# One search over 4096 adjacency values at a step's head in place of eight searches over 512

## Chip, cores and metric

The kernel runs on one core of a Trainium2 chip. The metric is device time in microseconds (us), the median of several runs; smaller is better. The median before is 1730.13 us, from three runs between 1729.29 and 1730.58 us.

## What is computed

`x` is 4096 x 512 and `adj` is 4096 x 4096 (sparse, with a filled diagonal), both float32. Two graph layers follow each other, each with a residual:

```python
# layer 0
h = relu(layernorm(x))
q, k, v = h @ Wq + bq, h @ Wk + bk, h @ Wv + bv
a = q @ k.T / sqrt(512) + adj + adj
x = x + softmax(a, axis=-1) @ v
# layer 1
h = relu(layernorm(x))
wh = (h @ weight).reshape(n, 8, 64)
awh_i, awh_j = (wh * linear_i).sum(2), (wh * linear_j).sum(2)
e = leaky_relu(awh_i[:, None, :] + awh_j[None, :, :], 0.2)
e = e + ((1.0 - adj) * -1e10)[:, :, None]
a = softmax(e, axis=1)
x = x + einsum('ijh,jhf->ihf', a, wh)
```

In layer 1 the term with 1e10 outweighs everything else: as long as a row's largest adjacency entry stands clear of the second largest, the softmax is a one-hot at the largest entry, and the layer adds the row `wh[argmax(adj[i])]`. The kernel looks for that argmax and for the gap between the two largest entries of every row. It has a general branch for the case in which the gap is too small, which isn't taken with this data.

## The kernel before

Four engines and one DMA queue work at once: TensorE (PE) multiplies, VectorE (DVE) and ScalarE (ACT) handle the rest on chip, GpSimd (POOL) does small pieces, and SyncE (SP) issues nearly all DMAs in a fixed order. Each engine's program is written out by hand and runs strictly in order; semaphores join them. Every float32 product is made as three float16 products of high and low halves (`split_mm`, L1005, three matmuls for each of four chunks: 12 matmuls of 128 x 512, called a group here).

A first phase of some 215 us prepares the weights, the values `v`, the transposed activations `ht` and the rows' left factors `tb`. Then comes the main phase: `main_phase` (L239) calls `step(tq, ta, tl)` of every engine, 34 times. A tile is 128 rows of the 4096, and there are 32 of them (NT). A step works on three tiles at once: `tq` gets its scores, `ta` (one tile behind) its exponentials and its product with `v`, and `tl` (two tiles behind) its layer-1 part. All but the first two and the last two steps have all three tiles; they are the 30 steps with `tq` = 2 to 31. Within a step, everything goes in eight slices g = 0 to 7 of 512 columns (NB = 8, BW = 512).

TensorE's order in a step (L1062 to L1093): for each g the score group of `tq` into one of four banks (`qk_ps[g % 4]`, L1072; from the fifth on it waits for the eviction four slices back, L1070), then, from g = 2 on, `product(ta, g - 2)` (L1095), which waits for a transposed slice of weights (`pt_in`, L1096). At g = 4, behind product 2, comes the group of `tl` into `wh_ps` (L1086), which waits for `h1t_in` (L1083): the transposed activations of layer 1, brought by a DMA transpose. The last two products end the step, and the next step's scores follow.

VectorE's order in a step (L831 to L909): the head divides the finished product of `tl` and adds the residual into `x1` (L847, waits for the step before to end on TensorE), then takes the layer norm's statistics (L850, L853). Then for each g: `p_low(ta, g)` (L825, the low half of the weights, waits for ScalarE's high half `p_hi`, and releases the DMA transpose of slice g), `max` over 512 adjacency values (L866, waits for the adjacency slice, `adj_in`), `max_index` (L869, shown as a load of eight values and a FIND_INDEX8), the eviction of the scores (L871, waits for TensorE's `qk_done`; it adds the adjacency slice into the scores in place, so the search must come before it) and the row maximum of the slice (L874). After g = 0 comes the normalization of `x1` into `xt` (L883), after g = 2 the low half of layer 1's activations (`h1s`, L887). After the last slice come the shift for the exponentials (L877, L879) and the joining of the eight searches into one index and one gap (L897 to L909). `settle()` is a wait for VectorE's own earlier instructions; `alone()` is a semaphore instruction of the sequencer in front of certain instructions.

ScalarE's order (L612): exponentials and `p_hi` copies of `ta`, slice by slice, one exponential ahead; after the copy of g = 2 the relu of `xt` (L630, waits for L883); at g = 5 the eviction of `wh_ps` (L638).

SyncE's order (L367): for each g the transpose of weights (L346, waits for `p_low` of g) and the load of an adjacency slice for the tile after next (L373); at g = 1 the store of `x1` (L361); at g = 3, behind transpose and load of that slice, the transpose of layer 1's activations (`transpose_h1`, L356, waits for L887).

```python
                    if tl is not None and g == 3:

                        transpose_h1(tl)
```

Of the kernel before, what the change touches and what calls it, by code (L numbers as in the profile page):

```python
# [1 line left out]

# [3 lines left out]
N, D, P = 4096, 512, 128  # L23
# [3 lines left out]
BW = 512  # L27
NB = N // BW
# [45 lines left out]
def build(nc, x, adj, wq, bq, wk, bk, wv, bv, w1, lin_i, lin_j, out):  # L74
    f32, f16 = mybir.dt.float32, mybir.dt.float16
    i32, u32 = mybir.dt.int32, mybir.dt.uint32
    ALU, ACT, AX = mybir.AluOpType, mybir.ActivationFunctionType, mybir.AxisListType
    RMAX = bass.bass_isa.ReduceOp.max
    ds = bass.ds
# [6 lines left out]
    with ExitStack() as ctx:  # L86
        def sb(name, shape, dt):
            return ctx.enter_context(nc.sbuf_tensor(name, shape, dt))

        def sem(name):  # L90
            return ctx.enter_context(nc.semaphore(name))
# [4 lines left out]
        rows = sb("rows", [P, 2, N], f32)  # L96
# [11 lines left out]
        ident = sb("ident", [P, P], f32)  # L108
        aij = sb("aij", [P, NT, 2 * H], f32)
        r_all = sb("r_all", [P, NT], f32)  # L110
        cm = sb("cm", [P, NB, 8], f32)
        ci = sb("ci", [P, NB, 8], u32)
        block_base = sb("block_base", [P, NB], f32)
        cidx = sb("cidx", [P, NB], f32)
        ceq = sb("ceq", [P, NB], f32)
        top = sb("top", [P, 8], f32)
        off2 = sb("off2", [P, 2], f32)
        idxf_all = sb("idxf_all", [P, NT], f32)
        idx16 = sb("idx16", [NT, P], f16)
        pcol = sb("pcol", [P, 1], f32)  # L120
        idx_all = sb("idx_all", [P, NT], u32)
# [81 lines left out]
        adj_in = [[sem(f"adj{p}{g}_in") for g in range(NB)] for p in range(2)]  # L203
# [252 lines left out]
        def _(pool):  # L456
            step_n = Count(pool_step)

            def settle():
# [2 lines left out]

            pool.memset(ident[:, :], 0.0).then_inc(ident_0, 1)
            pool.memset(mhalf[:, :], -0.5)
            pool.iota(block_base[:, :], pattern=[[BW, NB]], base=0, channel_multiplier=0,
                      allow_small_or_imprecise_dtypes=True)
            pool.memset(aij[:, :, :], 0.0).then_inc(aij_zero, 1)
            pool.iota(pcol[:, :], pattern=[[1, 1]], base=0, channel_multiplier=1,
                      allow_small_or_imprecise_dtypes=True).then_inc(consts_ok, 1)
            pool.wait_ge(ident_0, 1)  # L470
            pool.affine_select(out=ident[:, :], in_=ident[:, :], compare_op=ALU.not_equal, fill=1.0,
                               base=0, pattern=[[-1, P]], channel_multiplier=1).then_inc(ident_ok, 1)
# [195 lines left out]
        def _(dve):  # L668
            chain = Count(dve_step)

            def link(ins):

                chain.inc(ins)

            def settle():
                dve.wait_ge(dve_step, chain.now())

            def alone():


                dve.sem_inc(dve_stood, 1)
# [143 lines left out]
            def p_low(ta, g):  # L825
                dve.wait_ge(p_hi, NB * ta.t + g + 1)
                nc.vector.scalar_tensor_tensor(split[:, g % SLOTS, 1], rows[:, ta.par, g * BW:(g + 1) * BW],  # L827
                                               P_UP, split[:, g % SLOTS, 0],
                                               ALU.mult, ALU.subtract).then_inc(p_lo, 1)

            def step(tq, ta, tl):  # L831
                ahead = 2 if tq is None and ta is not None else 0
                for g in range(ahead):
                    p_low(ta, g)
                if tl is not None:

                    dve.wait_ge(exp_done, NB * (tl.t + 1))
                    link(nc.vector.reduce_sum(tot[:, 0:1], sums[:, tl.par], AX.X))
                    settle()
                    link(nc.vector.tensor_scalar(tot[:, 1:2], tot[:, 0:1], P_UP * V_UP, None, op0=ALU.mult))  # L840
                    settle()
                    link(nc.vector.reciprocal(rinv[:, 0:1], tot[:, 1:2]))
                    settle()
                    dve.wait_ge(av_done, NB * (tl.t + 1))
                    dve.wait_ge(xb_ok, tl.t + 1)
                    dve.wait_ge(x1_out, 16 * tl.t)
                    nc.vector.scalar_tensor_tensor(x1[:, :], av_ps[:, :], rinv[:, 0:1], xt[:, tl.par],  # L847
                                                   ALU.mult, ALU.add).then_inc(x1_ok, 1)
                    dve.wait_ge(x1_ok, tl.t + 1)
                    link(nc.vector.bn_stats(stats[:, 0], x1[:, :]))  # L850
                    settle()
                    alone()
                    nc.vector.bn_aggr(mv[:, 0], stats[:, 0]).then_inc(x1_stats, 1)  # L853
                for g in range(NB):
                    if ta is not None and g >= ahead:
                        p_low(ta, g)
                    if ta is not None and tq is None and g == 3:
                        dve.wait_ge(idxt_mm, 1)
                        nc.vector.tensor_scalar(idx16[:, :], idxt_ps[0:NT, 0:P], float((NT - 1) * P), None,
                                                op0=ALU.subtract).then_inc(idx16_ok, 1)  # L860
                    if tq is not None:
                        s = rows[:, tq.par, g * BW:(g + 1) * BW]

                        dve.wait_ge(adj_in[tq.par][g], 16 * (tq.n + 1))
                        alone()
                        link(nc.vector.max(cm[:, g], s))  # L866
                        settle()
                        alone()
                        nc.vector.max_index(ci[:, g], cm[:, g], s)  # L869
                        dve.wait_ge(qk_done, NB * tq.t + g + 1)  # L870
                        nc.vector.scalar_tensor_tensor(s, qk_ps[g % 4][:, :], r_all[:, ds(tq.t, 1)], s,  # L871
                                                       ALU.add, ALU.add).then_inc(s_done, 1)
                        dve.wait_ge(s_done, NB * tq.t + g + 1)
                        link(nc.vector.reduce_max(bmax[:, g:g + 1], s, AX.X))  # L874
                        if g == NB - 1:
                            settle()
                            link(nc.vector.reduce_max(rmax[:, :], bmax[:, :], AX.X))  # L877
                            settle()
                            nc.vector.tensor_scalar(shift[:, tq.par:tq.par + 1], rmax[:, :], -2.0, None,  # L879
                                                    op0=ALU.mult).then_inc(shift_ok, 1)  # L880
                    if tl is not None and g == 0:
                        dve.wait_ge(rstd1_ok, tl.t + 1)
                        nc.vector.tensor_scalar(xt[:, tl.par], x1[:, :], mv[:, 0, 0:1], rstd[:, 0:1],  # L883
                                                op0=ALU.subtract, op1=ALU.mult).then_inc(h1_ok, 1)
                    if tl is not None and g == 2:
                        dve.wait_ge(h1_hi, tl.t + 1)
                        nc.vector.scalar_tensor_tensor(h1s[:, 1], xt[:, tl.par], 0.0, h1s[:, 0],  # L887
                                                       ALU.max, ALU.subtract).then_inc(h1_lo, 1)
                    if tl is not None and g == (5 if tq is not None else NB - 1):
                        dve.wait_ge(wh_mm, tl.t + 1)  # L890
                        nc.vector.tensor_scalar(aij[:, ds(tl.t, 1), :].rearrange("p a n -> p (a n)"),
                                                aij_ps[:, 0:2 * H], 1.0 / W_UP, None, op0=ALU.mult).then_inc(aij_ok, 1)
                if tq is not None:

                    settle()
                    alone()
                    link(nc.vector.max(top[:, :], cm[:, :, :].rearrange("p a b -> p (a b)")))  # L897
                    link(nc.vector.tensor_copy(cidx[:, :], ci[:, :, 0]))
                    settle()
                    nc.vector.tensor_scalar(ceq[:, :], cm[:, :, 0], top[:, 0:1], None, op0=ALU.is_equal)  # L900
                    link(nc.vector.tensor_tensor(cidx[:, :], cidx[:, :], block_base[:, :], ALU.add))
                    link(nc.vector.tensor_scalar(off2[:, :], top[:, 0:2], 1.0, BIG, op0=ALU.subtract, op1=ALU.mult))
                    settle()
                    link(nc.vector.tensor_tensor(cidx[:, :], cidx[:, :], ceq[:, :], ALU.mult))
                    link(nc.vector.tensor_tensor(gap_all[:, ds(tq.t, 1)], off2[:, 0:1], off2[:, 1:2], ALU.subtract))
                    settle()
                    link(nc.vector.reduce_max(idxf_all[:, ds(tq.t, 1)], cidx[:, :], AX.X))
                    settle()
                    link(nc.vector.tensor_copy(idx_all[:, ds(tq.t, 1)], idxf_all[:, ds(tq.t, 1)]))  # L909


            per_step = 4 + 2 * NB + 1 + 8
            dve.wait_ge(wh_zero, 16)

            def all_argmax():
# [267 lines left out]
```

## Time and profile before

| | |
|---|---|
| median of 3 runs | 1730.13 us (1729.29 to 1730.58) |
| span of the profiled execution, first to last instruction | 1725.3 us |
| median less that span | 4.8 us |
| PE / DVE / ACT / POOL busy | 1632.9 / 1189.5 / 425.0 / 182.2 us |

The profile shows one execution; the only time that it gives for it is the span. A row of the timeline is: start, duration, engine, line, operation, what it writes and reads, and in brackets the idle time of the engine in front of it and what ended that. Starts of neighbouring VectorE instructions lie some 0.09 us closer than their durations, since the end of one overlaps the start of the next.

### The profile page before, as it was taken

The page shows a single profiled execution, that of the slowest core. Times are in us where ns is not written, and L with a number is a line of the kernel's source. Part 1 is how long each engine was busy: PE and PEld are TensorE (multiplying, and loading weights), DVE is VectorE, ACT ScalarE, POOL GpSimd, SP SyncE. Part 2 cuts the span into 40 slices and gives each one's busy share as a digit, 9 for nine tenths or more (in the row PEclk, how much of TensorE's full clock was granted, in tenths as well). Part 3 has the DMA queues.
Part 4 walks back from the last instruction along what each step waited for, and adds up shares of the span by engine and source line. Part 5 has one row for each costly group of instructions (what it writes and reads, how often), then busy time and mean ns, then how long its engine had stood idle before and what let it go on. Part 6 is the DMA issues. An engine that isn't in the chain of part 4 may idle for free.

```text
span 1725.3 us, 25036 instructions
## 1 busy us (share of the span) xinstructions
PE 1632.9 (95%) x7817; PEld 741.9 (43%) x7817; DVE 1189.5 (69%) x2509; ACT 425.0 (25%) x942; POOL 182.2 (11%) x197
## 2 busy tenths in 40 slices
PE   6899999999999999999999999999999999999932
PEld 3334444444444444444444444444444444444410
DVE  4988597766777777777777777777777777777422
ACT  2233322222222222222222222222222222222200
POOL 1333300000000000000000000000000000000161
PEclk9999999999999999999999999999999999999966
DMA  6455445555555555555555555555555555553569
GB/s 231 104 134 165 128 136 132 121 117 122 122 125 126 121 124 120 122 123 127 122 122 127 128 128 128 128 128 128 128 122 123 123 126 127 120 122 81 141 181 191
DMA packets 412032, 225.11 MB, mean 130 GB/s; under 512 B 345696, under 2 KB 345696, under 8 KB 411872
## 3 DMA queue, kind: packets, MB, share of 16 engines
q1 hardware_dynamic: 405216, 207.96, 50.4%
q0 software_dynamic: 6784, 16.78, 4.4%
q8 instruction: 14, 0.23, 0.1%
q14 instruction: 18, 0.15, 0.0%
HBM read 107.22 MB, written 33.56 MB: 82 GB/s over the span
## 4 chain that ended last, share of the span: by engine, by line
PE 85%; DVE 7%; issue 3%; POOL 2%; DMA 1%; ACT 0%; SPq 0%; POOLq 0%; DVEq 0%; ACTq 0%
PE bank L1005 84%; POOL ht L522 1%; DVE rows L697 1%; DVE h1t L709 1%; DVE ht L994 1%; DVE stats L686 1%; DVE rows L702 1%; DMA h1t<-h1s 1%; DVE ci L869 0%; DVE cm L866 0%; DVE rows L871 0%; POOL rstd L480 0%; PE bank L1018 0%; DVE wijf L759 0%; PE bank L1155 0%
## 5 line engine op out<-in xcount | busy, mean ns | idle before, releaser
L1005 PE MATMUL bank<-v,work 128*128 128x512 f16 x3072 | 693.9, 379 | 4.6 <-DMA work<-gmat 3.7
L1005 PE MATMUL bank<-ht,tb 128*128 128x512 f16 x3072 | 693.3, 379 | 0.0
L1005 PEld LDWEIGHTS bank<-v,work 128*128 128x128 f16 x3072 | 300.1, 98 | 367.6 <-DMA work<-gmat 5.9
L1005 PEld LDWEIGHTS bank<-ht,tb 128*128 128x128 f16 x3072 | 298.1, 98 | 355.6
L871 DVE SCALAR_TENSOR_TENSOR rows<-bank,r_all,rows 128x512 f32<-128x512 f32 x256 | 189.1, 739 | 205.7 <-PE bank L1005 205.7
L608 ACT ACTIVATE rows<-rows,shift 128x512 f32<-128x512 f32 x256 | 181.5, 709 | 415.7 <-DVE shift L879 415.7
L874 DVE TENSOR_REDUCE bmax<-rows 128x1 f32<-128x512 f32 x256 | 175.6, 686 | 8.9
L827 DVE SCALAR_TENSOR_TENSOR gmat<-rows,gmat 128x512 f16<-128x512 f32 x256 | 175.6, 686 | 5.8 <-ACT gmat L624 5.8
L866 DVE MAX8 cm<-rows 128x8 f32<-128x512 f32 x256 | 175.9, 687 | 0.2 <-DVE r_all L822 0.2
L869 DVE FIND_INDEX8 ci<-cm,rows 128x8 uint32<-128x512 f32 x256 | 175.2, 684 | 0.0
L624 ACT ACTIVATE gmat<-rows 128x512 f16<-128x512 f32 x256 | 154.8, 616 | 12.2 <-DMA work<-gmat 9.1
L638 ACT ACTIVATE whs<-bank 128x512 f32<-128x512 f32 x32 | 19.1, 597 | 395.7 <-PE bank L1005 395.7
L847 DVE SCALAR_TENSOR_TENSOR x<-bank,rinv,xt 128x512 f32<-128x512 f32 x32 | 24.0, 750 | 120.7 <-PE bank L1005 120.7
L1005 PE MATMUL bank<-w1p,h1t 128*128 128x512 f16 x384 | 90.7, 387 | 15.0 <-DMA h1t<-h1s 15.0
L478 POOL TENSOR_SCALAR rstd<-mv 128x1 f32<-128x1 f32 (+1 forms) x40 | 16.9, 423 | 830.1 <-DVE mv L853 777.7
L515 POOL TENSOR_TENSOR xt<-xt,bvb 128x512 f32<-128x512 f32 x32 | 43.4, 1357 | 539.5 <-DMA xt<-in_x_dram 539.5
L1005 PE MATMUL bank<-work,ht 128*128 128x512 f16 x384 | 84.9, 379 | 10.7 <-DVE v L714 7.6
L1005 PE MATMUL bank<-ht,gmat 128*128 (+1 forms) x384 | 84.2, 379 | 0.0
L630 ACT ACTIVATE h1s<-xt 128x512 f16<-128x512 f32 x32 | 20.1, 630 | 246.7 <-DVE xt L883 246.7
L1005 PEld LDWEIGHTS bank<-w1p,h1t 128*128 128x128 f16 x384 | 37.8, 99 | 62.7 <-DMA h1t<-h1s 16.5
L1005 PEld LDWEIGHTS bank<-work,ht 128*128 (+1 forms) x384 | 37.0, 98 | 58.1 <-issue 12.4
L1005 PEld LDWEIGHTS bank<-ht,gmat 128*128 128x128 f16 x384 | 37.6, 98 | 45.3
(96 smaller groups left out, 695.7 us busy)
## 6 DMA issues: line engine op xcount, KB each, us to landing
rows<-in_adj_dram SPq DMA_DIRECT2D x256, 256.0 KB, 3.1
rows<-in_x_dram SPq DMA_DIRECT2D x8, 1024.0 KB, 6.1
tt_scratch<-rows SPq DMA_DIRECT2D x8, 1024.0 KB, 5.0
tb<-tt_scratch SPq DMA_DIRECT2D x32, 256.0 KB, 2.7
xt<-in_x_dram SPq DMA_DIRECT2D x32, 256.0 KB, 3.0
out_dram<-x SPq DMA_DIRECT2D x32, 256.0 KB, 3.3
out_dram<-ht POOLq DMA_DIRECT2D x8, 1024.0 KB, 19.5
wh_scratch<-whs SPq DMA_DIRECT2D x31, 256.0 KB, 3.3
```

Of the source, the lines that this page charges most:

```text
L515: nc.gpsimd.tensor_tensor(xt[:, ta.par], xt[:, ta.par], bvb[:, :], ALU.add).then_inc(xb_ok, 1)
L608: nc.scalar.activation(rows[:, ta.par, g * BW:(g + 1) * BW], rows[:, ta.par, g * BW:(g + 1) * BW], ACT.Exp, scale=2.0, bias=shift[:, ta.pa ...
L624: nc.scalar.activation(split[:, g % SLOTS, 0], rows[:, ta.par, g * BW:(g + 1) * BW], ACT.Copy, scale=P_UP)\
L630: nc.scalar.activation(h1s[:, 0], xt[:, tl.par], ACT.Relu).then_inc(h1_hi, 1)
L638: nc.scalar.activation(whs[:, :], wh_ps[:, :], ACT.Copy, scale=1.0 / W_UP).then_inc(wh_ok, 1)
L827: nc.vector.scalar_tensor_tensor(split[:, g % SLOTS, 1], rows[:, ta.par, g * BW:(g + 1) * BW], P_UP, split[:, g % SLOTS, 0], ALU.mult, ALU ...
L847: nc.vector.scalar_tensor_tensor(x1[:, :], av_ps[:, :], rinv[:, 0:1], xt[:, tl.par], ALU.mult, ALU.add).then_inc(x1_ok, 1)
L866: link(nc.vector.max(cm[:, g], s))
L869: nc.vector.max_index(ci[:, g], cm[:, g], s)
L871: nc.vector.scalar_tensor_tensor(s, qk_ps[g % 4][:, :], r_all[:, ds(tq.t, 1)], s, ALU.add, ALU.add).then_inc(s_done, 1)
L874: link(nc.vector.reduce_max(bmax[:, g:g + 1], s, AX.X))
L1005: ins = nc.tensor.matmul(dst, a, b, start=first and n == 0 and m == 0, stop=last and n == len(cs) - 1 and m == 2)
```

## The change

Between the head and the slices, VectorE takes one `max` over all 4096 adjacency values of the row tile and one `max_index` over the same values. The eight searches, the iota `block_base` and the joining of the eight results go away. Where a step has both `tq` and `ta`, `p_low` of slices 0 and 1 moves to the step's beginning and that of slice 2 between the two searches. The programs of SyncE, ScalarE and TensorE aren't touched.

```diff
-        cm = sb("cm", [P, NB, 8], f32)
-        ci = sb("ci", [P, NB, 8], u32)
-        block_base = sb("block_base", [P, NB], f32)
-        cidx = sb("cidx", [P, NB], f32)
-        ceq = sb("ceq", [P, NB], f32)
+        ci = sb("ci", [P, 8], u32)
...
-            pool.iota(block_base[:, :], pattern=[[BW, NB]], base=0, channel_multiplier=0,
-                      allow_small_or_imprecise_dtypes=True)
...
             def step(tq, ta, tl):
-                ahead = 2 if tq is None and ta is not None else 0
-                for g in range(ahead):
+                ahead = 0 if ta is None else 3 if tq is not None else 2
+                for g in range(min(ahead, 2)):
                     p_low(ta, g)
                 if tl is not None:
...
                     nc.vector.bn_aggr(mv[:, 0], stats[:, 0]).then_inc(x1_stats, 1)
+                if tq is not None:
+
+                    row = rows[:, tq.par]
+                    for g in range(NB):
+                        dve.wait_ge(adj_in[tq.par][g], 16 * (tq.n + 1))
+                        alone()
+                    link(nc.vector.max(top[:, :], row))
+                    for g in range(2, ahead):
+                        p_low(ta, g)
+                    settle()
+                    alone()
+                    link(nc.vector.max_index(ci[:, :], top[:, :], row))
+                    settle()
                 for g in range(NB):
                     if ta is not None and g >= ahead:
                         p_low(ta, g)
...
                     if tq is not None:
                         s = rows[:, tq.par, g * BW:(g + 1) * BW]
 
-                        dve.wait_ge(adj_in[tq.par][g], 16 * (tq.n + 1))
-                        alone()
-                        link(nc.vector.max(cm[:, g], s))
-                        settle()
-                        alone()
-                        nc.vector.max_index(ci[:, g], cm[:, g], s)
                         dve.wait_ge(qk_done, NB * tq.t + g + 1)
...
                     settle()
-                    alone()
-                    link(nc.vector.max(top[:, :], cm[:, :, :].rearrange("p a b -> p (a b)")))
-                    link(nc.vector.tensor_copy(cidx[:, :], ci[:, :, 0]))
-                    settle()
-                    nc.vector.tensor_scalar(ceq[:, :], cm[:, :, 0], top[:, 0:1], None, op0=ALU.is_equal)
-                    link(nc.vector.tensor_tensor(cidx[:, :], cidx[:, :], block_base[:, :], ALU.add))
+                    link(nc.vector.tensor_copy(idx_all[:, ds(tq.t, 1)], ci[:, 0:1]))
+                    link(nc.vector.tensor_copy(idxf_all[:, ds(tq.t, 1)], ci[:, 0:1]))
                     link(nc.vector.tensor_scalar(off2[:, :], top[:, 0:2], 1.0, BIG, op0=ALU.subtract, op1=ALU.mult))
                     settle()
-                    link(nc.vector.tensor_tensor(cidx[:, :], cidx[:, :], ceq[:, :], ALU.mult))
                     link(nc.vector.tensor_tensor(gap_all[:, ds(tq.t, 1)], off2[:, 0:1], off2[:, 1:2], ALU.subtract))
-                    settle()
-                    link(nc.vector.reduce_max(idxf_all[:, ds(tq.t, 1)], cidx[:, :], AX.X))
-                    settle()
-                    link(nc.vector.tensor_copy(idx_all[:, ds(tq.t, 1)], idxf_all[:, ds(tq.t, 1)]))
-
-
-            per_step = 4 + 2 * NB + 1 + 8
+
+
+            per_step = 4 + NB + 7
```

## Rows read from the trace of the kernel before

**Rows 1.** The page, busy time of the engines and share of the span.

```profile
PE 1632.9 (95%) x7817; PEld 741.9 (43%) x7817; DVE 1189.5 (69%) x2509; ACT 425.0 (25%) x942; POOL 182.2 (11%) x197
```

**Rows 2.** The chain that ended last: start, length, work.

```profile
390.20 1220.79 PE bank L1005 x5952
```

**Rows 3.** Windows, one whole step: length, busy per engine, clock, DMA share, GB/s.

```profile
813.19:857.52 44.33, 44.33 (x218) 20.25 (x216) 31.42 (x68) 11.23 (x26) 2.52 (x3) 1.00 0.53 124
```

**Rows 4.** Groups of VectorE's instructions in that step: busy, mean ns | idle before.

```profile
L871 DVE SCALAR_TENSOR_TENSOR rows<-bank,r_all,rows 128x512 f32<-128x512 f32 x8 | 5.9, 739 | 6.7 <-PE bank L1005 6.7
L866 DVE MAX8 cm<-rows 128x8 f32<-128x512 f32 x8 | 5.5, 687 | 0.0
...
L869 DVE FIND_INDEX8 ci<-cm,rows 128x8 uint32<-128x512 f32 x8 | 5.5, 685 | 0.0
...
L897 DVE MAX8 top<-cm 128x8 f32<-128x64 f32 x1 | 0.2, 228 | 0.0
```

**Rows 5.** Timeline of VectorE, a step's shift and the next step's head.

```profile
806.76 0.16 DVE L877 TENSOR_REDUCE rmax<-bmax 128x1 f32<-128x8 f32 x1
806.95 0.15 DVE L879 TENSOR_SCALAR shift<-rmax 128x1 f32<-128x1 f32 x1
...
813.19 0.75 DVE L847 SCALAR_TENSOR_TENSOR x<-bank,rinv,xt 128x512 f32<-128x512 f32 x1 [3.65 <-PE bank L1005]
...
814.82 0.18 DVE L853 BATCH_NORM_AGGREGATE mv<-stats 128x2 f32<-128x6 f32 x1 [0.15 <-DVE stats L850]
814.94 0.69 DVE L827 SCALAR_TENSOR_TENSOR gmat<-rows,gmat 128x512 f16<-128x512 f32 x1
815.55 0.69 DVE L866 MAX8 cm<-rows 128x8 f32<-128x512 f32 x1
816.38 0.09 DVE L869 MATCH_VALUE_LOAD ci<-cm,rows 128x8 f32 x1
816.46 0.69 DVE L869 FIND_INDEX8 ci<-cm,rows 128x8 uint32<-128x512 f32 x1
817.06 0.73 DVE L871 SCALAR_TENSOR_TENSOR rows<-bank,r_all,rows 128x512 f32<-128x512 f32 x1
...
826.45 0.68 DVE L827 SCALAR_TENSOR_TENSOR gmat<-rows,gmat 128x512 f16<-128x512 f32 x1
```

**Rows 6.** Timeline of SyncE's DMA issues in that step.

```profile
827.31 1.24 SPq L346 DMA_TRANSPOSE work<-gmat  x1
828.75 0.42 SPq L373 DMA_DIRECT2D rows<-in_adj_dram  x1
829.36 1.24 SPq L356 DMA_TRANSPOSE h1t<-h1s  x1
...
848.07 0.43 SPq L373 DMA_DIRECT2D rows<-in_adj_dram  x1
```

**Rows 7.** Line L356 from 520 to 800 us, seven transposes: issue to landing.

```profile
DMA to landing us min/median/max: 3.3/3.5/3.8
```

**Rows 8.** Timeline of TensorE: score group of slice 4, then layer 1's group.

```profile
828.36 2.75 PE L1005 MATMUL bank<-ht,tb 128*128 128x512 f16 x12
...
833.54 2.75 PE L1005 MATMUL bank<-w1p,h1t 128*128 128x512 f16 x12
```

**Rows 9.** Timeline of ScalarE: copy of slice 1, relu, copy of slice 3.

```profile
809.79 0.61 ACT L624 ACTIVATE gmat<-rows 128x512 f16<-128x512 f32 x1
...
819.08 0.63 ACT L630 ACTIVATE h1s<-xt 128x512 f16<-128x512 f32 x1 [7.46 <-DVE xt L883]
...
820.33 0.61 ACT L624 ACTIVATE gmat<-rows 128x512 f16<-128x512 f32 x1
```

**Rows 10.** Timeline of TensorE: the first product, and two layer-1 groups.

```profile
246.37 2.76 PE L1005 MATMUL bank<-v,work 128*128 128x512 f16 x12 [2.14 <-DMA work<-gmat]
...
390.20 2.76 PE L1005 MATMUL bank<-w1p,h1t 128*128 128x512 f16 x12 [0.61 <-DMA h1t<-h1s]
...
1652.06 5.30 PE L1005 MATMUL bank<-w1p,h1t 128*128 128x512 f16 x12 [12.92 <-DMA h1t<-h1s]
```

## The prediction

> **What bounds the kernel now.** Start with the busy shares: PE 95%, DVE 69% [rows 1]. An average over stages decides nothing, so the chain of waits comes next: from 390.20 us on, 1220.79 us without a break are TensorE's matmuls, 5952 of them [rows 2]. One step of that stretch, from one residual eviction to the next, is the test: TensorE is busy for 44.33 us of 44.33, VectorE for 31.42 [rows 3]. VectorE stands for 6.7 us before score evictions [rows 4] and 3.65 us before the residual [rows 5], both times for TensorE. So in the 30 full steps TensorE never waits: work taken from VectorE buys nothing there, and work moved forward on VectorE costs nothing until something TensorE needs comes late. The question is how much room each such thing has. I count t from the residual's start (813.19) [rows 5].
>
> The tightest is layer 1's group, which needs the transposed activations. Its path in rows: p_low of slice 3 on VectorE at t = 13.26 (826.45) [rows 5]; then on SyncE the transpose of slice 3, an adjacency load, and only then the layer-1 transpose at t = 16.17 (829.36) [rows 6]; 3.5 us to landing [rows 7], so t = 19.67; TensorE takes the group at t = 20.35 (833.54) [rows 8]. **The room is 20.35 - 19.67 = 0.68 us.** The low half of the activations (L887) stands just ahead of that p_low, so whatever delays VectorE between the head and slice 3 goes through both.
>
> **What the change removes in front of that p_low.** The p_low of slices 0 and 1, 0.61 us each from start to start (814.94 to 815.55): 1.22. Three searches (slices 0, 1 and 2), each 1.51 from 815.55 to 817.06 [rows 5]: 4.53. Sum 5.75 us.
>
> **What it adds there.**
> - The long MAX8. No row has one. From 64 to 512 values it goes from 228 to 687 ns [rows 4], 1.025 ns a value, so 4096 values take 0.687 + 3584 x 0.001025 = 4.36 us. Ends: 0.69 (as if length were free) and 8 x 0.687 = 5.5 (as if nothing were saved). I take the line through the two rows, since both are the same operation on the same engine. From start to start 0.09 less: 4.27.
> - The long FIND_INDEX8: 685 ns at 512 values [rows 4], as long as MAX8 there; I take the same line and ends: 4.36, plus 0.03 for the settle behind it, which is the gap from L877's end to L879 (806.92 to 806.95) [rows 5]: 4.39. Its load of eight values: 0.08 (816.38 to 816.46) [rows 5]. The p_low of slice 2 stays in the path; lying between the searches it covers MAX8's own settle.
> - Eight waits for adjacency slices and eight semaphore instructions in front of MAX8. The slices have long landed: the last is issued at 848.07 [rows 6], 9.5 us before the next residual (813.19 + 44.33 = 857.52) [rows 3]. Behind this wait stands VectorE's whole step, but it is met on arrival. The sequencer's own time is not free: with a settle and one semaphore instruction the gap is 0.15 (before L853), with a settle alone 0.03, so 0.12 each, eight times 0.96, of which some 0.15 hide under L853 (0.18 long) [rows 5]. I take 0.8; ends 0 (all hidden, as one such pair is before every MAX8 now) and 1.3 (register arithmetic besides).
>
> Sum 4.27 + 0.08 + 4.39 + 0.8 = 9.54. **Net delay of p_low 3: 9.54 - 5.75 = 3.79 us.** It starts at t = 17.05, the layer-1 transpose is issued at 19.96 and lands at 23.46: **3.11 us after TensorE wants it, in every full step.** TensorE's program is in order and has nothing to put in the hole; the head of the next step hangs on TensorE's last product, so the delay neither shrinks nor piles up.
>
> **What stays covered.** Score eviction 0 moves to t = 1.75 + 0.8 + 4.27 + 0.61 + 0.08 + 4.39 = 11.90 and is over by 12.65; the fifth score group wants its bank at t = 15.17 (828.36) [rows 8], 2.5 us later. If the searches took the 5.5 each of the far end, eviction 0 would end near 14.9, still in time. Eviction 0 starts 8.03 later than now (817.06, t = 3.87) [rows 5], and with it the relu behind L883 moves from t = 5.89 to 13.9 [rows 9]; ScalarE's copy for slice 3 comes 1.25 + 0.61 after the relu's start [rows 9], so p_hi 3 is there at 15.8, 1.3 before p_low 3. The p_lows 0 and 1 now wait at the step's beginning: the copy of slice 1 ends at 810.40 [rows 9], so they are through by 811.1 and the three small divisions by 811.7, 1.5 us before the residual; their two transposes and loads go out earlier on SyncE, which then stands at the store of x1 as before. GpSimd loses one iota of the first phase. Behind the last slice, nine small instructions become four; VectorE waits there, so nothing is gained.
>
> **The edges.** In step 0 the search is in the path that ends in TensorE's wait of 2.14 us for the first product [rows 10]. With the search in front, evictions follow TensorE; but the first comes 9 us after the start, and the fourth bank runs out. Between 0 and 2.14 I take a gain of 1.0. The step of the last tile has no adjacency load in front of its layer-1 transpose, which is worth 0.61 (828.75 to 829.36) [rows 6].
>
> **Sum.** 30 x 3.11 = 93.3; less 1.0, less 0.6, less 0.6 for a step whose group already waits 0.61 at 390 us [rows 10]: **+91 us**. The profiled span becomes 1725.3 + 91 = 1816.3; the runs' median lies 4.8 above the span, which gives **1821 us**.
>
> **A rule that says otherwise.** Per step VectorE loses 8 x (0.687 + 0.685 + 0.09) = 11.7 us of searches and gains 4.36 + 4.36 + 0.09 = 8.8, some 2.9 us less, 93 us over 32 steps. If its busy time were the bound, the time would fall toward 1637 us; the 10.3 us for which it waits on TensorE in a step [rows 4, 5] say that it isn't. The Trainium skill, VectorE: DVE Perf Modes, Rules for kernel authors, advises to minimize the number of chained VectorE instructions; by that rule alone this change is right, and the instruction count does fall.
>
> **Rivals.**
> 1. *Not slower.* The room of 0.68 us swallows the delay. It does so if the net delay is under 0.68, that is if both long searches together take under 4.27 + 4.39 - 3.11 = 5.5 us, 0.68 ns a value, against 1.025 in the rows. For it: no row has a long one. Against it: MAX8's two lengths lie on a line with a positive foot. Time: 1729 to 1731. Chance 0.05.
> 2. *Faster*, VectorE being the bound somewhere that I don't see. The full steps leave nothing, and step 0 and 390 hold under 3 us together. Time: 1726 at best without the unseen. Chance 0.04.
> 3. *The clock falls as well.* TensorE now rests some 3 us in each step. After a wait of 2.14 us a group of 12 took 2.76 us [rows 10], as in the full steps at a granted clock of 1.00 [rows 3, 8], that is 2.4 GHz; after 12.92 us it took 5.30 [rows 10], the lower level of 1.2 GHz. A rest of 3.1 us is nearer to the first. If one group a step ran at the lower level: 30 x 2.55 = 77 more, 1898 us. Chance 0.06. The Trainium skill, TensorE: Matmul & The Clock Gate, HAM oscillation, tells of a kernel that lost its clock again in every turn of a loop to DMA waits.
> 4. *A smaller hole.* Cheap waits and a quick transpose together with a cheaper FIND_INDEX8 leave under 1.8 us a step: 1734 to 1780 us. Chance 0.05.
>
> **How the numbers follow.** The forecast has 0.80. Its low end: the waits hidden (-0.8) and the landing at 3.3 less a little for a queue that is emptier by then (-0.4), 1.9 a step, 57 - 2 = 55, 1785 us. Its high end: 1.3 for the waits (+0.5), landing 3.8 (+0.3), 3.9 a step, 117 - 2 = 115, 1845 us. A FIND_INDEX8 a little off the line either way adds some 5 us at both ends: 1780 to 1850. The far end of 5.5 us a search (1914) gets no weight, with two rows for the slope. Faster by over 0.2% (3.5 us, about what can be told from no change) has 0.04, within it 0.05, slower 0.80 + 0.06 + 0.05 = 0.91.
>
> **What would show it.** In the profile after: a wait of TensorE for the layer-1 transpose in each of 30 steps, some 3.1 us, about 93 in all, and a step of 47.4 us; MAX8 and FIND_INDEX8 of 128x4096 near 4.36 us each; a gap near 0.8 in front of MAX8; no wait of TensorE for score evictions in full steps; clock 1.00 in them. The prediction is wrong if TensorE's chain is unbroken, if the long searches are off the line, or if the wait shows up at another group.

## The result and the profile after

The change makes the kernel slower: 1881.96 us median (1876.48 to 1884.71, four runs) against 1729.71 us, a ratio of 1.088 with a 95% interval of 1.0866 to 1.0894. The forecast was slower by 91 us, 1821 us with a range of 1780 to 1850; measured are 152 us more. The direction was right and the size was not. The profiled execution, the fastest of the four, took 1876.48 us with a span of 1874.7 us, 149.4 us more than the span before.

VectorE's part of the change did what it says. From the page of the kernel after, the busy times and VectorE's two searches:

```profile
PE 1678.6 (90%) x7817; PEld 749.1 (40%) x7817; DVE 1105.1 (59%) x1677; ACT 421.5 (22%) x942; POOL 171.0 (9%) x196
...
L837 DVE MAX8 top<-rows 128x8 f32<-128x4096 f32 x32 | 141.7, 4428 | 25.1 <-issue 24.2
L842 DVE FIND_INDEX8 ci<-top,rows 128x8 uint32<-128x4096 f32 x32 | 141.4, 4419 | 0.0
```

VectorE has 832 instructions less than in [rows 1] and is busy for 84 us less. A search pass costs 4.43 and 4.42 us, and 24.2 us of idle time with no releaser stand in front of the long MAX8, in 31 of 32 cases. All that is on an engine that doesn't bound. What TensorE waits for in the whole kernel is in its table of waits (us in total, times, longest):

```profile
PE bank L980 <- DMA h1t<-h1s: 118.2, 32, 12.8
```

Before the change the two last tiles and one step near 390 us made up this wait; the same row read 15.0 us in 3 waits. Now all 30 full steps have it. One step, VectorE first (start, duration; t = 0 is 872.90):

```profile
872.90 0.75 DVE L824 SCALAR_TENSOR_TENSOR x<-bank,rinv,xt 128x512 f32<-128x512 f32 x1 [1.61 <-PE bank L980]
...
875.55 4.43 DVE L837 MAX8 top<-rows 128x8 f32<-128x4096 f32 x1 [0.83 <-issue]
879.90 0.67 DVE L804 SCALAR_TENSOR_TENSOR gmat<-rows,gmat 128x512 f16<-128x512 f32 x1
880.49 0.08 DVE L842 MATCH_VALUE_LOAD ci<-top,rows 128x8 f32 x1
880.56 4.42 DVE L842 FIND_INDEX8 ci<-top,rows 128x8 uint32<-128x4096 f32 x1
885.23 0.75 DVE L855 SCALAR_TENSOR_TENSOR rows<-bank,r_all,rows 128x512 f32<-128x512 f32 x1 [0.25 <-DVE ci L842]
...
890.43 0.68 DVE L804 SCALAR_TENSOR_TENSOR gmat<-rows,gmat 128x512 f16<-128x512 f32 x1
```

SyncE's issues in the same step:

```profile
891.29 1.25 SPq L325 DMA_TRANSPOSE work<-gmat  x1
892.74 0.42 SPq L352 DMA_DIRECT2D rows<-in_adj_dram  x1
893.35 1.24 SPq L335 DMA_TRANSPOSE h1t<-h1s  x1
```

And TensorE:

```profile
890.66 2.75 PE L980 MATMUL bank<-v,work 128*128 128x512 f16 x12
896.84 4.03 PE L980 MATMUL bank<-w1p,h1t 128*128 128x512 f16 x12 [3.42 <-DMA h1t<-h1s]
900.66 0.51 PE L980 MATMUL bank<-wij,h1t 128*128 128x16 f16 x12
```

The p_low of slice 3 starts at t = 17.53, where [rows 5] have 13.26; the layer-1 transpose is issued at t = 20.45 instead of 16.17 [rows 6]; TensorE, which is through with product 2 at 893.25 (890.66 + 2.59, the pitch of a group), stands until 896.84: a hole of 3.59 us. Then comes what the forecast left out: the group of 12 matmuls takes 3.82 us to the next instruction's start where it took 2.59. The windows of the step before show why (length, busy of PE, PEld, DVE, ACT, POOL, then the granted clock, DMA share, GB/s):

```profile
844.00:847.50 3.50, 0.00 (x0) 0.00 (x0) 1.51 (x3) 0.00 (x0) 0.00 (x0) 0.93 0.96 225
847.50:851.50 4.00, 4.00 (x12) 1.50 (x13) 0.00 (x0) 0.00 (x0) 1.26 (x1) 0.64 1.14 242
851.50:856.00 4.50, 4.50 (x33) 2.24 (x32) 1.36 (x3) 2.33 (x5) 0.00 (x0) 1.00 0.08 28
```

TensorE rests in the first stretch; in the second, the group runs at a granted clock of 0.64 on average, part of it at the lower level of 1.2 GHz; from the third on it is 1.00 again, 2.4 GHz.

Of the 30 groups, 24 run slowed (4.0 to 5.3 us), 6 at 2.76. All 32 groups of layer 1 together, before and then after (count, busy, mean ns, idle before):

```profile
L1005 PE MATMUL bank<-w1p,h1t 128*128 128x512 f16 x384 | 90.7, 387 | 15.0 <-DMA h1t<-h1s 15.0
L980 PE MATMUL bank<-w1p,h1t 128*128 128x512 f16 x384 | 129.1, 506 | 118.2 <-DMA h1t<-h1s 118.2
```

Sum over the kernel, from rows: TensorE's idle time before the 30 groups is 103.9 us, 0.6 was there before; the groups are busy for 129.1 us in place of 90.7, +38.4; the idle times that rows show are some 0.15 us shorter than the hole from start to start (3.42 against 3.59 here), 30 x 0.15 = 4.5; the score groups behind carry 2.0 more (695.3 against 693.3 us busy). Together 148.2 of the span's 149.4 us.

### The profile page after: what moved, and what is told of

The parts are those of the page before. It is cut to its first block, busy times and chain, and to the rows that moved or that the text cites. A ratio compares the mean times of both kernels' runs of the same rounds, so it can differ in the third digit from the quotient of the medians.

```text
span 1874.7 us, 23685 instructions
## 1 busy us (share of the span) xinstructions
PE 1678.6 (90%) x7817; PEld 749.1 (40%) x7817; DVE 1105.1 (59%) x1677; ACT 421.5 (22%) x942; POOL 171.0 (9%) x196
## 4 chain that ended last, share of the span: by engine, by line
PE 48%; DVE 23%; issue 15%; DMA 6%; SPq 3%; POOL 2%; DVEq 1%; ACT 0%; POOLq 0%; ACTq 0%
PE bank L980 48%; DVE ci L842 8%; DMA h1t<-h1s 6%; DVE rows L855 4%; SPq L325 2%; DVE x L824 1%; DVE gmat L804 1%; POOL ht L499 1%; DVE stats L827 1%; DVE h1s L871 1%; DVE top L837 1%; DVE xt L867 1%; DVE rows L674 1%; SPq L352 1%; DVE h1t L686 1%
## 5 line engine op out<-in xcount | busy, mean ns | idle before, releaser
L980 PE MATMUL bank<-ht,tb 128*128 128x512 f16 x3072 | 695.3, 380 | 2.0 <-DVE rows L855 2.0
L980 PE MATMUL bank<-w1p,h1t 128*128 128x512 f16 x384 | 129.1, 506 | 118.2 <-DMA h1t<-h1s 118.2
L837 DVE MAX8 top<-rows 128x8 f32<-128x4096 f32 x32 | 141.7, 4428 | 25.1 <-issue 24.2
L842 DVE FIND_INDEX8 ci<-top,rows 128x8 uint32<-128x4096 f32 x32 | 141.4, 4419 | 0.0
L980 PEld LDWEIGHTS bank<-w1p,h1t 128*128 128x128 f16 x384 | 43.8, 121 | 197.8 <-DMA h1t<-h1s 133.9
L455 POOL TENSOR_SCALAR rstd<-mv 128x1 f32<-128x1 f32 (+1 forms) x40 | 9.0, 224 | 852.1 <-DVE mv L830 801.0
```

The lines of the kernel that those rows point to most:

```text
L837: link(nc.vector.max(top[:, :], row))
L842: link(nc.vector.max_index(ci[:, :], top[:, :], row))
L980: ins = nc.tensor.matmul(dst, a, b, start=first and n == 0 and m == 0, stop=last and n == len(cs) - 1 and m == 2)
```

## The experiments

The theory to test, A: TensorE loses time in two ways, both through one wait; the transpose for layer 1's group comes late because VectorE is delayed ahead of slice 3, and the rest lets the clock fall. Against it stand other causes for the slow group (B), other late things (C), and an effect of the long instructions as such (D). Beside these runs the kernel before took 1729.2 to 1729.6 us.

**Filling the hole (e_fill).** The dummy group in TensorE's step:

```diff
                     if tl is not None and g == 4:
+                        if tq is not None:
+                            split_mm(bank[5][:, :],
+                                     lambda c: ((tb[:, tq.par, 0, c], tb[:, tq.par, 1, c]),
+                                                (ht[:, 0, c, 0:BW], ht[:, 1, c, 0:BW])), range(C))
                         pe.wait_ge(h1t_in, 16 * (tl.t + 1))
```

> Twelve matmuls of 128x512 into the unused bank 5 stand in front of TensorE's wait for the layer-1 transpose in the 30 full steps; their result is read by nobody. Theory A (two losses: the late transpose, and TensorE's rest of 3.4 us letting its clock fall): the 12 matmuls take 2.6 us out of the rest, which shrinks to some 0.85 us; the layer-1 group takes 2.75 us again instead of 4.0 to 4.3, and the time falls by the clock's part alone, 30 x 1.4 = 42 us, to about 1840. Rival B (the group is slow for another reason than TensorE's rest, such as the DMA traffic at that moment): the group stays near 4.2 us and the time near 1882.

Measured: 1837.9 us (1836.55 to 1838.2), ratio 1.0626 (1.061 to 1.0642). TensorE's timeline, typical of 29 of the 30 (in the last, whose step has no adjacency load, no rest is left):

```profile
829.75 2.75 PE L980 MATMUL bank<-ht,tb 128*128 128x512 f16 x12
833.43 2.76 PE L980 MATMUL bank<-w1p,h1t 128*128 128x512 f16 x12 [0.93 <-DMA h1t<-h1s]
```

The group that stands before the wait is the dummy one; the transpose still comes as late, but the rest is 0.93 us (0.74 to 1.31 in the 29) and no group of the 30 is slowed. 44 us come back by giving TensorE useless work: this is the clock's part, separated from the wait's, and rival B is out.

**The order on SyncE (e_sp_first).** The layer-1 transpose goes in front of slice 3's transpose and load:

```diff
                 for g in range(NB):
+                    if tl is not None and g == 3:
+                        transpose_h1(tl)
                     if ta is not None:
                         transpose(ta, g)
...
                     if tl is not None and g == 3:
-                        transpose_h1(tl)
                         sp.dma_start(xt[:, tl.par], x_rows[tl.t + 2]).then_inc(x_in[tl.par], 16)
```

> SyncE issues the layer-1 transpose ahead of slice 3's transpose and adjacency load, no longer behind them. Theory A: the issue comes some 2.65 us earlier (893.35 to 890.7 in the step at 872.90), so the wait falls from 3.45 to 0.4 to 0.8 us, the clock stays at 1.00, the group at 2.75 us: 1742 to 1756 us. Rival B: each late group costs its slow clock however short the wait: 30 x 1.4 = 42 us more, about 1795. Rival C (the long search hurts in other places too, by score evictions): TensorE then waits for evictions, time above 1800.

Measured: 1746.35 us (1745.49 to 1746.93), ratio 1.0098 (1.0083 to 1.0114). TensorE's waits for the layer-1 transpose and for score evictions:

```profile
PE bank L981 <- DMA h1t<-h1s: 27.8, 32, 12.8
PE bank L981 <- DVE rows L856: 2.0, 2, 1.5
```

Both waits for evictions stand before the full steps. The 30 rests are 0.20 to 0.64 us long, all 30 groups take 2.76 us. 136 of the 152 us are back with both long searches in place, by the order of three DMA issues. Rivals B and C are out.

**One wait in front of MAX8 (e_one_wait).**

```diff
-                    for g in range(NB):
-                        dve.wait_ge(adj_in[tq.par][g], 16 * (tq.n + 1))
-                        alone()
+                    dve.wait_ge(adj_in[tq.par][0], 16 * NB * (tq.n + 1))
+                    alone()
...
-                        .then_inc(adj_in[t][g], 16)
+                        .then_inc(adj_in[t][0], 16)
...
-                                 adj_rows[ta.t + 2][:, g * BW:(g + 1) * BW]).then_inc(adj_in[ta.par][g], 16)
+                                 adj_rows[ta.t + 2][:, g * BW:(g + 1) * BW]).then_inc(adj_in[ta.par][0], 16)
```

> All eight adjacency loads of a row count on one semaphore, and the long MAX8 has one wait and one semaphore instruction in front of it instead of eight. Theory A: the gap of 0.83 us in front of MAX8 falls to some 0.1, the wait for the transpose from 3.45 to 2.7 us; the clock falls less often, since the rest is nearer to the 2.14 us after which it had not fallen: 1815 to 1845 us. Rival B (the gap is something else than the eight pairs): gap, wait and time as after the change, 1882 us.

Measured: 1831.78 us (1830.47 to 1835.26), ratio 1.0591 (1.0574 to 1.0607). VectorE's timeline at a head, and two of TensorE's layer-1 groups:

```profile
814.40 0.18 DVE L830 BATCH_NORM_AGGREGATE mv<-stats 128x2 f32<-128x6 f32 x1 [0.15 <-DVE stats L827]
814.55 4.43 DVE L836 MAX8 top<-rows 128x8 f32<-128x4096 f32 x1
```

```profile
932.01 2.76 PE L979 MATMUL bank<-w1p,h1t 128*128 128x512 f16 x12 [2.85 <-DMA h1t<-h1s]
979.27 4.16 PE L979 MATMUL bank<-w1p,h1t 128*128 128x512 f16 x12 [2.75 <-DMA h1t<-h1s]
```

The gap of 0.83 us is gone, so it was the eight pairs. The p_low of slice 3 comes 16.75 us after the residual (861.32 to 878.07) instead of 17.53, the rests shrink to some 2.8 us, and 12 of the 30 groups are slowed instead of 24; the two above follow each other with nearly the same rest, and only one of them is slow. So 0.78 us less of delay is worth 50 us between the medians, and 41 between the profiled spans (1874.7 and 1833.5): 21 of waits, 18 of slowed groups, the rest behind them.

**The layer-1 group one slice later (e_pe_later).**

```diff
-                    if tl is not None and g == 4:
+                    if tl is not None and g == 5:
                         pe.wait_ge(h1t_in, 16 * (tl.t + 1))
```

> TensorE takes the layer-1 group one slice later (g = 5, behind product 3), which gives the transpose 5.2 us more. Theory A: the room is enough for a delay of 3.4 us, no wait and no fall of the clock are left, 1726 to 1733 us, level with the kernel before; the whole loss came in through this one wait. Rival C (other things come late as well: ScalarE's eviction of the group and VectorE's, which hold the slices 6 and 7): waits for the transposes of slices 4 to 7 take its place, 1 to 2 us a step, 1760 to 1790.

Measured: 1728.76 us (1727.41 to 1729.47, 11 runs), ratio 0.9997 (0.9988 to 1.0006). A step in the windows:

```profile
793.98:838.31 44.33, 44.33 (x217) 20.25 (x216) 29.03 (x42) 11.12 (x26) 2.25 (x4) 1.00 0.53 124
```

TensorE is busy throughout again, as in [rows 3], while VectorE is busy for 29.03 us instead of 31.42. The whole loss came in through this one wait; the saving on VectorE is real, and no gain of time from it can be told.

**A delay without a long search (b_delay_4, b_delay_7).** The kernel before, with statistics that nobody reads (4 or 7 times 0.60 us):

```diff
                     nc.vector.bn_aggr(mv[:, 0], stats[:, 0]).then_inc(x1_stats, 1)
+                    if tq is not None:
+                        for i in range(4):
+                            nc.vector.bn_stats(spare[:, i], x1[:, :])
```

> The kernel before, with its eight short searches, and four more statistics of x1 (128x512, 0.60 us each from start to start, written to a spare tile that nobody reads) behind the head of each step that has a score tile. Theory A: 2.4 us of delay less the room of 0.68 us leave a wait of some 1.7 us for the layer-1 transpose in each of 30 steps; TensorE had kept its clock after a rest of 2.14 us, so it keeps it here: 1729 + 30 x 1.7 = 1780 us, between 1774 and 1786. Rival B (the clock falls after any rest of over a microsecond): some 40 us more, 1820.

> The same with seven statistics, 4.2 us. Theory A (only the delay of VectorE between the head and slice 3 counts, not the long search as such): a wait of some 3.5 us in each of 30 steps and a lower clock behind most of them, group 4.0 to 4.3 us, as after the change: 1870 to 1890 us with no long search in the kernel. Rival D (the long instructions themselves do something, to the clock or to the DMAs): the waits alone, 1729 + 105 = 1834.

Measured: 1781.3 us (1780.08 to 1782.09), ratio 1.0297 (1.028 to 1.0314), and 1837.34 us (1834.91 to 1838.9), ratio 1.0619 (1.0601 to 1.0637). The first came as expected in time, though its 1.5 us a step turned out to be split, 0.55 and 0.9; the second didn't: it landed on rival D's number. The table of TensorE's waits for b_delay_7, and one step:

```profile
PE bank L1009 <- DMA work<-gmat: 72.8, 32, 2.3
PE bank L1009 <- DMA h1t<-h1s: 35.8, 25, 12.4
```

```profile
868.45 2.76 PE L1009 MATMUL bank<-v,work 128*128 128x512 f16 x12 [2.31 <-DMA work<-gmat]
...
882.45 2.76 PE L1009 MATMUL bank<-w1p,h1t 128*128 128x512 f16 x12 [0.88 <-DMA h1t<-h1s]
```

A delay in that place meets a second wait, which I had not counted: product 0 needs the transpose of slice 0, whose p_low stands behind the head in the kernel before. There, in the kernel before, SyncE issues the transpose of slice 0 and TensorE begins product 0:

```profile
815.87 1.26 SPq L346 DMA_TRANSPOSE work<-gmat  x1
```

```profile
820.59 2.75 PE L1005 MATMUL bank<-v,work 128*128 128x512 f16 x12
```

With a landing of 3.1 us (median of the page) the room is 1.6 us, an estimate. The delay of 4.2 us is therefore taken in two rests, 2.3 and 0.9 us, and the clock falls in few steps: 6 of the 30 product groups are slowed, in two runs of three steps, and none of layer 1's groups in these steps. The expectation fell for the reason that the split of the rest was missing in it; D needed a run of its own.

Both runs hold a second reading that bears on the prediction. The product after the rest of 2.14 us [rows 10], which had kept its clock, comes before the first step that these edits change. Here it is in b_delay_4:

```profile
246.76 4.36 PE L1009 MATMUL bank<-v,work 128*128 128x512 f16 x12 [2.15 <-DMA work<-gmat]
```

The granted clock is 0.62 from 246.76 to 251.00 us, where the kernel before has 1.00 from 246.37 to 249.00. In b_delay_7 the same product takes 4.43 us after 2.15.

**The p_low move undone (e_undo_plow).** The kernel after, with the slices' p_low where they were:

```diff
-                ahead = 0 if ta is None else 3 if tq is not None else 2
+                ahead = 2 if tq is None and ta is not None else 0
```

> The kernel after with p_low of slices 0 to 2 back in the slices, behind the long searches, where the kernel before has them. Theory A: the p_low of slices 0 and 1 lie in the path again, 1.22 us; the wait grows from 3.45 to 4.7 us, and the clock falls behind each of them: 1882 + 37 + up to 30, 1920 to 1950 us. Rival E (the p_low move is worth nothing, since nobody waits for slices 0 and 1): 1882.

Measured: 2043.91 us (2042.74 to 2045.55), ratio 1.1821 (1.1801 to 1.1841), far above both. The expectation had counted only the layer-1 wait; again it is product 0, whose p_low now stands behind both searches:

```profile
PE bank L980 <- DMA work<-gmat: 255.8, 32, 8.3
```

```profile
850.16 4.63 PE L980 MATMUL bank<-v,work 128*128 128x512 f16 x12 [8.30 <-DMA work<-gmat]
```

Eight us in each step and a slow group behind each; by then the layer-1 transpose, whose order on VectorE hasn't changed, is in time. So the p_low move isn't decoration: without it the same searches would have cost 314 us.

**The p_low move alone (b_plow_only).** In the kernel before, `ahead = 2 if ta is not None else 0`.

> The kernel before with p_low of slices 0 and 1 moved to the beginning of each step that has them, and the eight short searches kept. Theory A: the room for the layer-1 transpose grows from 0.68 to 1.9 us, the single wait of 0.61 us near 390 us goes away, TensorE is busy throughout the full steps as before: 1727 to 1730 us, no difference that can be told. Rival F (VectorE now waits for ScalarE's copies in front of the residual and delays the head): slower by up to 1 us a step, 1760.

Measured: 1729.16 us (1727.77 to 1730.05, 10 runs), ratio 0.9999 (0.999 to 1.0009). No wait in the full steps, as expected. The product after the rest of 2.16 us at 247.33 takes 2.76 us here.

**One rest of that length without a long search (c_plow_delay_9).** The p_low move of b_plow_only and the delay of b_delay_4 together, with nine statistics.

> The kernel before with its short searches, with p_low of slices 0 and 1 moved forward as in the change, and nine statistics of x1 (5.4 us) behind the head of a step. Theory A, amended (a delay of VectorE meets two waits, product 0 and layer 1's group; the p_low move shields product 0, so that the whole delay stands in one rest, and only a rest of over some 2.3 us lets the clock fall): room 0.68 + 1.22 = 1.9 us, one rest of 3.4 to 3.5 us in each of 30 steps, group 4.0 to 4.3 us in most: 1865 to 1890 us without a long search in the kernel. Rival D (the long instructions themselves bring the clock down): the waits alone, 1729 + 105 = 1834.

Measured: 1855.42 us (1849.3 to 1864.48), ratio 1.073 (1.0696 to 1.0765). Every full step now has a single rest for the layer-1 transpose, and groups with like rests differ:

```profile
1374.92 2.76 PE L1009 MATMUL bank<-w1p,h1t 128*128 128x512 f16 x12 [3.26 <-DMA h1t<-h1s]
1422.89 4.06 PE L1009 MATMUL bank<-w1p,h1t 128*128 128x512 f16 x12 [3.46 <-DMA h1t<-h1s]
1472.27 4.29 PE L1009 MATMUL bank<-w1p,h1t 128*128 128x512 f16 x12 [3.33 <-DMA h1t<-h1s]
1521.64 2.76 PE L1009 MATMUL bank<-w1p,h1t 128*128 128x512 f16 x12 [3.34 <-DMA h1t<-h1s]
```

13 of 30 are slowed. The time lies above D's 1834 and a little below A's 1865. D as the cause is out: the clock falls in a kernel without a long instruction, and in e_sp_first it holds with both long searches. That it falls less often than after the change, at rests of almost the same length, A doesn't explain; whether the long searches add to it isn't shown. The expectation's bound of some 2.3 us for a rest doesn't hold either: the product at 246.23 us takes 4.45 us after a rest of 2.15.

**Both repairs (e_both).** e_sp_first and e_one_wait together in the kernel after.

> The kernel after with both e_sp_first and e_one_wait. Theory A: the wait of 0.45 us that e_sp_first leaves is less than the 0.75 us which one semaphore in place of eight saves, so no wait is left in the full steps: 1726 to 1731 us, level with the kernel before; the gains add up until the room is positive and are worth nothing beyond it. Rival: the two don't add, 0.2 us a step or more is left, 1735.

Measured: 1727.11 us (1726.16 to 1727.89, 11 runs), ratio 0.9986 (0.9977 to 0.9995). No wait is left in the full steps. It is 0.14% below the kernel before; the interval leaves out 1, but the difference is under the 0.2% that the prediction took for no change. The profiled spans differ by 1.0 us, and the traces show where: from the first score group of the main phase to the first layer-1 group TensorE takes 84.46 us in place of 85.20, and from there to the layer-1 group near 390 us, which waited 0.61 before [rows 10], 88.91 in place of 89.43.

## Why the prediction missed

**The path: right.** TensorE bound, layer 1's group with the least room, the order VectorE, SyncE, landing: the wait stands where it was put, in 30 steps, and in e_pe_later and e_both, where it is gone, the loss is gone.

**The hole: a little small.** 3.11 us were forecast, 3.59 and 3.69 are found in two steps from start to start. Of the difference in the step shown, the long passes took 4.43 and 4.42 us instead of 4.36, the gap in front of MAX8 is 0.83 and begins a little later (MAX8 starts at t = 2.65, not 2.55), and FIND_INDEX8 is followed by 0.25 us of idle time, not 0.03. The eight pairs, priced at 0.8 from two gaps of 0.15 and 0.03, were right, as e_one_wait shows by taking them away. Over the kernel the hole cost some 108 us (103.9 + 4.5 - 0.6) where 92 were forecast, and alone it would have stayed inside the range: e_fill, where the transpose comes as late and no group is slowed, takes 1837.9 us.

**The clock: the step that failed.** The sum has no term for it; the forecast said clock 1.00 in the full steps, and the group shown runs at 0.64. Rival 3 had the fall at 0.06, with the argument that a rest of 3.1 us "is nearer to the first", the wait of 2.14 us after which the clock had held, than to the 12.92 us after which it had not. One row on either side, ten microseconds apart, says nothing of where between them the change of state lies; nearness was no evidence. And the first row was one outcome of two: after the same rest in the same place the product takes 2.76 us in the kernel before and in b_plow_only, 4.36 to 4.45 us in b_delay_4, b_delay_7 and c_plow_delay_9. What happened is rival 3 in 24 of 30 steps at a lower price each: 38.4 us of slower groups, 1.6 us each, where it had 2.55 in all 30, 77 us. With the hole and the 2.0 us of the score groups behind it gives 148 of the span's 149 us. Had the rival been given an even chance, the range would have had to reach toward its 1898 us. The Trainium skill, TensorE: Matmul & The Clock Gate, HAM oscillation, tells of a kernel that lost its clock again and again to DMA waits inside its loop; the trace agrees, with 24 of 30 groups slowed at rests of 2.4 to 3.8 us. I cited that section and then weighed it by distance.

**The cover: right for the change.** No full step has a wait for a score eviction, and p_low 0 and 1 were through before the residual. e_undo_plow shows what that cover is worth: its absence costs another 162 us.

**Step 0: the gain was smaller.** 1.0 us was taken. After the change TensorE waits 1.47 us for the first eviction, 0.58 in the step behind, and no more for product 0 in front of it: 2.05 in place of 2.14.

**The rule on instruction count.** The Trainium skill, VectorE: DVE Perf Modes, Rules for kernel authors, asks to minimize the count of chained VectorE instructions. Here the count fell by 832 and VectorE's busy time by 84 us, and the kernel lost 152 us. On VectorE's own time the trace agrees with it; the kernel's time hung on when VectorE finished one certain instruction.

**What stays open.** Which rests cost the clock. Rests of mostly 2.4 to 3.0 us were followed by a slow group 12 times in 30 (e_one_wait), rests near 3.3 us 13 times in 30 (c_plow_delay_9), and rests near 3.5 us 24 times in 30 (after the change). Between kernels the longer rests lost the clock more often, but inside one kernel length doesn't sort them: in e_one_wait every third group from 835.96 to 1552.63 us is slow, after rests of 2.54 to 2.85 us, and the two between hold, after 2.69 to 3.03. So the number of slow groups isn't forecast by the length of the rest alone; what else decides was not varied here, and the 38 us of slower groups are measured, not explained in their size.

## What to carry to other kernels

Where an engine is busy for 44.33 us of 44.33, don't ask what a change saves elsewhere, but list what that engine waits for with the room of each, and follow the moved work through every queue up to there; a merged instruction is as late as its last part for everything that stands behind it. Price a new hole on TensorE as the hole plus a slower stretch behind it, and if the rows show the clock holding at one rest and falling at another, give both outcomes real weight for any rest between them. When a long pass must stand at a step's head, look first at the order of issues behind it: three DMA issues in another order gave back 136 of 152 us here.

## What the runs showed of the hardware

- TensorE can be kept at its clock by useless work: twelve matmuls in an unused bank made the kernel 44 us faster without anything arriving sooner.
- The same group after the same rest (2.14 to 2.16 us, near 246 us) ran at full speed in two kernels (2.76 us) and slowed in three (4.36 to 4.45 us).
- A rest of 2.75 us and one of 2.85 us in the same kernel were followed by a slowed group (4.16 us) and by one at full speed (2.76 us).
- MAX8 and FIND_INDEX8 over 4096 values take 4.43 and 4.42 us, where eight of each over 512 take 5.5 and 5.5 [rows 4]: 1.04 ns a value from 512 to 4096.
- Eight satisfied waits, each with one semaphore instruction, hold VectorE for 0.83 us in front of the instruction behind them.
